# A tile's five matrix stages within three rounds in place of five, and VectorE operands moved to PSUM

### Which function is being tuned?

```python
e = item_emb[uv_adjacency]            # (4096, 64, 128), 100000 items
r = rating_emb[ratings]               # 5 ratings
p = user_emb[nodes]
x = relu(concat([e, r], -1) @ w1 + b1)
x = relu(x @ w2 + b2)
pb = broadcast_to(p[:, None, :], x.shape)
a = relu(concat([x, pb], -1) @ wa1 + ba1)
a = relu(a @ wa2 + ba2)
logits = (a @ wa3 + ba3)[..., 0]
attn = softmax(logits, axis=-1)       # over the 64 neighbours
return einsum('nk,nkd->nd', attn, x)
```

### What does the change do?

Constants set each stage's lag: a tile's l1 runs in the round of its transposes, l2 and a1 in the next, a2 in the one after; the first ScalarE and VectorE reads of `ps_a1` run at the start of that round. The sum of a tile comes 9 rounds after its transposes (11 before). In a round TensorE now goes transposes, l2, logits, broadcast, l1, a2, a1, and the other engines are ordered to match. Softmax, the one-hot rows and the denominators move to other rounds. After the last tile the broadcasts alternate between `ps_bc` and `ps_t`, and the shift of the logits comes before the sum. The rating column and the row mask are copied to PSUM once, and the one-hot comparison, the denominators and the user rows take an operand from there.

```diff
--- before.py
+++ after.py
@@ -51,17 +51,19 @@
 HT = 8
 
 
-LAG_L1, LAG_L2, LAG_A1, LAG_A2 = 1, 2, 3, 4
-LOGIT_DELAY = 2 * QT
+LAG_L1, LAG_L2, LAG_A1, LAG_A2 = 0, 1, 1, 2
+LAG_A1_HI = LAG_A1 + 1
+LOGIT_DELAY = QT + LAG_A2
 LAG_BC = LOGIT_DELAY + 2
 LAG_SUM = LAG_BC + 1
 
 R_PT, R_PCOPY, R_PW, R_PX = 12, 12, 13, 14
-R_USER0, R_USER1 = 15, 4
-R_ONEHOT = 2
-R_DEN_W, R_DEN_T, R_RDEN, R_OUT = 6, 7, 8, 11
-
-H_MAX, H_EXP = 0, 1
+R_USER0, R_USER1 = 15, 6
+R_ONEHOTS = (0, 4, 8, 15)
+R_DEN_W, R_DEN_T, R_RDEN, R_OUT = 3, 5, 6, LAG_SUM
+
+H_MAX = LOGIT_DELAY % QT
+H_EXP = H_MAX + 1
 
 USER_ROWS = 32
...
@@ -185,7 +186,8 @@
         ps_t, ps_l1, ps_l2, ps_a1 = ps("ps_t"), ps("ps_l1"), ps("ps_l2"), ps("ps_a1")
         ps_a2, ps_bc, ps_lg, ps_m = ps("ps_a2"), ps("ps_bc"), ps("ps_lg"), ps("ps_m")
         ps_out = ps_ut = ps_m[:, 0:P]
-        ps_den = ps_m[:, P:P + 1]
+        ps_den, ps_rating = ps_m[:, P:P + 1], ps_m[:, P + 1:P + 2]
+        ps_row = ps_m[:, P + 2:P + 2 + QT]
         ps_uw = ps_m[:, 2 * P:4 * P]
 
 
@@ -237,6 +239,14 @@
         def softmax_live(g, r):
             return not isinstance(g, int) or 0 < softmaxes(g, r) <= TILES // QT
 
+        def drained(g, r):
+
+            return isinstance(g, int) and GT * g + r >= TILES + 1
+
+        def bc_bank(g, r, lag):
+
+            return ps_t if drained(g, r - lag + LAG_BC) and (r - lag) % 2 else ps_bc
+
         def has_x(g):
...
@@ -462,9 +472,21 @@
             def group(g, rounds):
                 part = None
                 for r in range(rounds):
-                    items = has_x(g) and X_FIRST <= r and X_SP + X_ROUND * (r - X_FIRST) < P
-                    if items and (r - X_FIRST) % X_ROUNDS_PER_LOAD == 0:
+                    if live(g, r, LAG_A1_HI):
+                        act.wait_ge(s_a1, done(g, r, LAG_A1_HI))
+                        nc.scalar.activation(a1_hi[:, (r - LAG_A1_HI) % 2, :], ps_a1[:], ACT.Relu
+                                             ).then_inc(s_a1_hi, 1)
+                    if part is not None:
+                        load_items(part, r - 1, 3)
+                    part = None
+                    if has_x(g) and X_FIRST <= r and X_SP + X_ROUND * (r - X_FIRST) < P:
                         part = load_item_offsets(r)
+                    if live(g, r, LAG_L2):
+                        act.wait_ge(s_l2, done(g, r, LAG_L2))
+                        nc.scalar.activation(x2[:, (r - LAG_L2) % X2_SLOTS, :], ps_l2[:],
+                                             ACT.Relu, bias=b2_col[:, 0:1]).then_inc(s_x2, 1)
+                    if part is not None:
+                        load_items(part, r, 0)
                     if r % QT == H_EXP and softmax_live(g, r):
                         act.wait_ge(s_sub, softmaxes(g, r))
                         nc.scalar.activation(expo_hi[:], shifted[:], ACT.Exp)
...
                         act.wait_ge(s_l1, done(g, r, LAG_L1))
                         nc.scalar.activation(x1_hi[:, (r - LAG_L1) % 2, :], ps_l1[:], ACT.Relu
                                              ).then_inc(s_x1_hi, 1)
...
+                    if part is not None:
                         load_items(part, r, 1)
...
                     if r == X_FIRST - 1 and has_x(g):
                         act.wait_ge(s_x_off, g)
                     if live(g, r, LAG_A2):
                         act.wait_ge(s_a2, done(g, r, LAG_A2))
                         nc.scalar.activation(a2[:, (r - LAG_A2) % A2_SLOTS, :], ps_a2[:], ACT.Relu,
                                              bias=ba2_col[:, 0:1]).then_inc(s_a2f, 1)
-                    if items:
-                        load_items(part, r, 3)
+                    if part is not None:
+                        load_items(part, r, 2)
                     if r == R_PCOPY and group_live(g, 0) and group_live(g, -1):
                         act.wait_ge(s_ut, g + 2)
                         copy_user()
...
                                                 rating_s[:], ALU.mult, ALU.add))
+            step(nc.vector.tensor_copy(ps_rating, cst[:, C_RATING:C_RATING + 1]))
+            step(nc.vector.tensor_copy(ps_row, cst[:, C_ROW:C_ROW + QT]))
...
-            def make_onehot(g, q, more):
+            def make_onehot(g, q):
 
                 dve.wait_ge(s_rate, (g + 1) * 16 * QT)
                 nc.vector.tensor_tensor(
                     onehot[:, q % 2, :], rate_raw[:, q, :],
-                    cst[:, C_RATING:C_RATING + 1].broadcast_to([P, TILE]), ALU.is_equal
+                    ps_rating.broadcast_to([P, TILE]), ALU.is_equal
                 ).then_inc(s_onehot, 1)
 
             def user_split(g):
 
                 dve.wait_ge(s_uw, g + 1)
                 nc.vector.tensor_tensor(
-                    user_x[:], ps_uw.rearrange("p (h d) -> p h d", h=2),
+                    ps_uw.rearrange("p (h d) -> p h d", h=2),
+                    ps_uw.rearrange("p (h d) -> p h d", h=2),
                     ba1_all[:].rearrange("p (a d) -> p a d", a=1).broadcast_to([P, 2, D]), ALU.add
                 ).then_inc(s_ux, 1)
                 dve.wait_ge(s_ux, g + 1)
-                nc.vector.tensor_tensor(
-                    user_s[:].rearrange("p h d -> p (h d)"),
-                    user_x[:].rearrange("p h d -> p (h d)"),
-                    cst[:, C_SGN + 1:C_SGN + 2].broadcast_to([P, 2 * D]), ALU.mult
-                ).then_inc(s_us, 1)
+                nc.vector.tensor_scalar(user_s[:].rearrange("p h d -> p (h d)"), ps_uw,
+                                        cst[:, C_SGN + 1:C_SGN + 2], None, ALU.mult
+                                        ).then_inc(s_us, 1)
 
             def user_join(g, half):
 
                 dve.wait_ge(s_us, g + 1)
                 nc.vector.scalar_tensor_tensor(
-                    user_st[:, half, :], user_x[:, half, :], cst[:, C_LO + 1:C_LO + 2],
-                    user_s[:, half, :], ALU.mult, ALU.add).then_inc(s_ust, 1)
+                    user_st[:, half, :], ps_uw[:, D * half:D * half + D],
+                    cst[:, C_LO + 1:C_LO + 2], user_s[:, half, :], ALU.mult, ALU.add
+                ).then_inc(s_ust, 1)
...
+            def shift_logits(count):
+
+                dve.wait_ge(s_lg, count)
+                nc.vector.reduce_max(mx[:], by_edge(ps_lg), axis=AX.X).then_inc(s_max, 1)
+                dve.wait_ge(s_max, count)
+                nc.vector.tensor_scalar(mxb[:], mx[:], ba3_all[:, 0:1], None, ALU.add
+                                        ).then_inc(s_maxb, 1)
+                dve.wait_ge(s_maxb, count)
+                nc.vector.scalar_tensor_tensor(
+                    by_edge(shifted), by_edge(ps_lg), ba3_all[:, 0:1],
+                    mxb[:].rearrange("p (n a) -> p n a", a=1).broadcast_to([P, NPT, DEG]),
+                    ALU.add, ALU.subtract).then_inc(s_sub, 1)
 
             def group(g, rounds):
+                last_tiles = isinstance(g, int) and g == GROUPS
                 for r in range(rounds):
                     has_next = group_live(g, 0) and group_live(g, -1)
                     if live(g, r, 0):
                         dve.wait_ge(s_t, done(g, r, 0))
                         nc.vector.tensor_copy(e[:, r % 2, :], ps_t[:]).then_inc(s_e, 1)
+                    if live(g, r, LAG_A1_HI):
+                        dve.wait_ge(s_a1_hi, done(g, r, LAG_A1_HI))
+                        k = (r - LAG_A1_HI) % 2
+                        nc.vector.scalar_tensor_tensor(a1_lo[:, k, :], ps_a1[:], 0.0,
+                                                       a1_hi[:, k, :], ALU.max, ALU.subtract
+                                                       ).then_inc(s_a1_lo, 1)
+                    if last_tiles and r % QT == H_MAX and softmax_live(g, r):
+                        shift_logits(softmaxes(g, r))
                     if live(g, r, LAG_SUM):
                         dve.wait_ge(s_bc, done(g, r, LAG_SUM))
                         if live(g, r, LAG_SUM + 1):
                             dve.wait_ge(s_sum, done(g, r, LAG_SUM + 1))
-                        nc.vector.tensor_tensor(weighted[:], ps_bc[:],
+                        nc.vector.tensor_tensor(weighted[:], bc_bank(g, r, LAG_SUM)[:],
                                                 x2[:, (r - LAG_SUM) % X2_SLOTS, :], ALU.mult).then_inc(s_mul, 1)
-                    if r % QT == H_EXP and softmax_live(g, r):
-
-                        dve.wait_ge(s_exp, softmaxes(g, r))
-                        nc.vector.scalar_tensor_tensor(
-                            expo_w[:, r // QT % 2, :], ps_lg[:], cst[:, C_LO + 2:C_LO + 3],
-                            expo_hi[:], ALU.mult, ALU.subtract).then_inc(s_expo_w, 1)
-                    if live(g, r, LAG_L1):
-                        dve.wait_ge(s_x1_hi, done(g, r, LAG_L1))
-                        k = (r - LAG_L1) % 2
-                        nc.vector.scalar_tensor_tensor(x1_lo[:, k, :], ps_l1[:], 0.0,
-                                                       x1_hi[:, k, :], ALU.max, ALU.subtract
```

(155 more changed lines are left out.)

### What does the profiler show before the change?

The page is one execution under the profiler, slowest core; times in us unless marked ns, Lnnn a source line. Parts: engine busy times, 40 slices in busy tenths (PEclk is TensorE's granted clock), DMA queues, the critical chain, the costliest instruction groups (busy, mean ns, idle before and its releaser), DMA issues. The chain is left out here.

```text
span 2576.1 us, 50705 instructions
## 1 busy us (share of the span) xinstructions
PE 2430.4 (94%) x9987; PEld 1503.4 (58%) x9987; DVE 2097.9 (81%) x3634; ACT 1437.8 (56%) x2402; POOL 1918.2 (74%) x2022
## 2 busy tenths in 40 slices
PE   5999999999999999999999999999999999999997
PEld 3656566565665555656566565656565665565664
DVE  4878788787888878878788787888887888787887
ACT  2655565555555555555565555655555555555554
POOL 7777777777777777777777777777777777777772
PEclk9999999999999999999999999999999999999998
DMA  3222222222222222222222222222222222222220
GB/s 97 61 61 62 61 56 61 61 61 60 56 61 61 60 60 62 56 60 61 60 61 58 59 61 60 60 62 56 60 62 59 61 57 61 61 61 60 61 57 24
DMA packets 116803, 154.48 MB, mean 60 GB/s; under 512 B 65831, under 2 KB 79086, under 8 KB 116494
## 3 DMA queue, kind: packets, MB, share of 16 engines
q0 software_dynamic: 64576, 132.38, 19.6%
q1 hardware_dynamic: 46094, 18.96, 4.1%
q10 hardware_dynamic: 5952, 1.54, 0.3%
HBM read 150.60 MB, written 2.10 MB: 59 GB/s over the span
## 5 line engine op out<-in xcount | busy, mean ns | idle before, releaser
L401 POOL DMA_INDIRECT gathered<-in_item_emb,idx x2017 | 1916.9, 950 | 615.6 <-issue 604.9
L637 DVE SCALAR_TENSOR_TENSOR a_lo<-ps_a,a_hi 128x512 fp32r<-128x512 f32 x512 | 351.4, 686 | 279.5 <-ACT a_hi L486 277.1
L474 ACT ACTIVATE x_hi<-ps_l 128x512 fp32r<-128x512 f32 x512 | 303.9, 594 | 489.1 <-PE ps_l L790 487.2
L788 PE MATMUL ps_l<-e,w_f 128*128 128x512 f32 x1024 | 543.9, 614 | 10.0 <-DVE x_lo L622 7.4
L820 PE MATMUL ps_a<-x,wa_f 128*128 128x512 f32 x1024 | 523.4, 592 | 2.1 <-DVE a_lo L637 2.1
L480 ACT ACTIVATE x<-ps_l,b_col 128x512 f32<-128x512 f32 x512 | 350.7, 685 | 235.4 <-PE ps_l L714 225.6
L606 DVE COPY e<-ps_t 128x512 f32<-128x512 f32 x512 | 349.5, 683 | 85.4 <-PE ps_t L771 83.3
L790 PE MATMUL ps_l<-onehot,rating_st 128*128 128x512 f32 x512 | 414.6, 810 | 0.0
L622 DVE SCALAR_TENSOR_TENSOR x_lo<-ps_l,x_hi 128x512 fp32r<-128x512 f32 x512 | 350.8, 685 | 76.6 <-ACT x_hi L474 75.3
L822 PE MATMUL ps_a<-ind,user_st 128*128 128x512 f32 x512 | 408.2, 797 | 0.0
L771 PE MATMUL ps_t<-cst,gathered 128*128 128x128 f32 x2017 | 314.5, 278 | 95.8 <-DMA gathered<-in_item_emb,idx 92.4
(11 more groups left out here) (66 smaller groups left out, 2565.3 us busy)
## 6 DMA issues: line engine op xcount, KB each, us to landing
user_rows<-in_user_emb SPq DMA_DIRECT2D x3968, 0.5 KB
gathered_x<-in_item_emb ACTq DMA_DIRECT2D x2976, 0.5 KB
gathered<-in_item_emb,idx POOLq DMA_INDIRECT x2017
gathered_x<-in_item_emb SPq DMA_DIRECT2D x992, 0.5 KB
rate_raw<-in_ratings SPq DMA_DIRECT2D x128, 80.0 KB
idx<-in_edge_idx SPq DMA_DIRECT2D x128, 8.0 KB
x<-in_node_of_edge SPq DMA_DIRECT2D x1, 2048.0 KB, 13.6
out_rows_dram<-out_rows SPq DMA_DIRECT2D x32, 64.0 KB
```

Source lines behind the costliest of these rows:

```text
L401: return nc.gpsimd.indirect_dma_start(out=dst, out_offset=None, in_=table, in_offset=bass.IndirectOffsetOnAxis(ap=index, axis=0))
L637: nc.vector.scalar_tensor_tensor(a1_lo[:, k, :], ps_a1[:], 0.0, a1_hi[:, k, :], ALU.max, ALU.subtract).then_inc(s_a1_lo, 1)
L788: nc.tensor.matmul(ps_l1[:], w1_f[:, 0, :], e[:, t % 2, :], start=True, stop=False)
```

### How fast was the old version?

| | |
|---|---|
| time, median of 3 runs | 2575.14 us |
| profiled execution, time | 2577.94 us |
| profiled execution, span | 2576.1 us |
| TensorE matmul busy | 2430.4 us (94%), 9987 instructions |
| VectorE busy | 2097.9 us (81%) |
| ScalarE busy | 1437.8 us (56%) |
| GpSimd busy | 1918.2 us (74%), 2022 instructions |
| mean busy share of the 16 DMA engines in most slices | 20% |

### What was predicted before the run?

The prediction took GpSimd's 2017 serial gathers to bound the kernel. From 2575.1 us it took off 7.5 us for PSUM operands and 8 us for the tail, giving 2559.6, say 2560 us, range 2553 to 2570.

### What happened to the run time?

Change in run time: +24.7%.

The changed kernel takes 3211.31 us, the median of 5 runs (3210.86 to 3213.60), against 2575.5 us for the one before in the same comparison: ratio 1.2467, 95% interval 1.2451 to 1.2482. It is 636 us slower.

The account below looks back on a forecast made before the run.

Parts of the forecast that it names:

- What paced the kernel before: Whole kernel: GpSimd's 2017 serial gathers set 4.92 us a round, while TensorE needs 4.24 us for one without logits.
- TensorE keeps up in the new order: TensorE's rounds after the change: the four-round cycle was counted at about 18 us, within GpSimd's 19.7 us.
- The rival that was named: TensorE's rounds: copy between a tile's transposes and product stalls TensorE; 0.08 us over pace gives 2600 us; slower: chance 0.07.
- a slack of 0.68 us a round: TensorE's spare time each round under GpSimd's pace, 4.92 - 4.24 us, less 0.2 for logits.
- VectorE operands from PSUM give 7 to 8 us back: GpSimd's gathers: 11 us excess over flat 1.25 us each, about 2 from setup; PSUM operands return 7 to 8 us.
- The tail shortens by 8 us: After the last tile's transposes: 37 us become 28, about 12 to the logits and 16 after; 8 us counted saved.
- the forecast sum of 15.5 us: Whole kernel: total gain expected, 7.5 us from PSUM operands plus 8 us from the tail.

### Why was the prediction wrong?

The forecast was 2560 us (2553 to 2570), faster with a chance of 0.86. Measured: 3211.3 us, 25% slower. The main cause is a wait that the forecast left out: the broadcast matmul, now ahead of l1, waits in every round for VectorE to have read the only PSUM bank that it writes. Two waits come up below. The first is this one, and it is taken away by moving the broadcast matmul to the end of TensorE's round. The second is l1's wait for the copy made in the same round, and it is taken away by letting l1 read the copy of the round before (another tile's rows, with the same work). Step by step:

- **What paced the kernel before: right.** GpSimd's 2017 gathers at about 1.25 us set 4.92 us a round, and TensorE could do a plain round in 4.24 us. With both waits taken away, plain rounds are 4.25 us and GpSimd waits 8.6 us for slots in all, as before (10.7 us).
- **TensorE keeps up in the new order, "about 18 us against 19.7" for four rounds: this step failed, and it is most of the result.** Four rounds take 5.83 + 5.78 + 5.79 + 6.44 = 23.8 us in a stretch of the trace after, and 16 rounds 98.89 us, 6.18 us each. The count isn't written out, but 18 us is TensorE's own work, three rounds of 4.24 us and one of 5.43 with logits: it has no term for the broadcast's second wait, the one for its only PSUM bank to be read. The reader, VectorE's product, runs in the same round behind the copy of the transposes and the a1 split. The main cause of the measured time is that wait: TensorE is idle 637.1 us in front of the broadcast, 1.28 us in a plain round and 1.9 to 2.8 us in one behind the logits. With only the broadcast matmul moved to the end of TensorE's round the kernel took 2659.4 us, 552 us less; with only the product moved to the front of VectorE's round, 2747.5 us. And the kernel before, with nothing changed but its broadcast put behind the transposes, took 3952.2 us. In one round a group, the idle time of 2.80 us is also followed by a fall of the granted clock to 0.50 for 2.6 us (about 52 us in all, an estimate), which the forecast had no term for either.
- **The rival that was named, the copy and l1 of a tile chained within a round: the right kind of loss, with a sixth of the size.** It was held to hide in a slack of 0.68 us a round, less 0.2 for logits. With the first wait gone, it costs 94 us: letting l1 read the copy of the round before took the kernel from 2659.4 to 2565.2 us. A plain round was 4.60 us with the chain and 4.25 without, which is within the slack. The miss is in the other rounds: the one with logits takes 5.44 us, 1.2 more than a plain one of before (0.3 us a round on average, not 0.2), and behind it VectorE reaches the copy late, so that round takes 5.0 to 5.9 us. The average was 5.09 us against GpSimd's 4.92. Leaving out seven eighths of the max and shift of the logits gave back 56 us.
- **VectorE operands from PSUM give 7 to 8 us back: near, as a size, though no run undid these operands alone.** In the kernel without the two waits the last gather starts at 2529.23 us, against 2535.65 before, 6.4 us earlier, and the stretched gathers are gone: none is above 0.96 us from 1000 to 1240 us, where the kernel before has five, of 1.08 to 1.42 us. Two of them, from the trace before:

```profile
1199.04 0.43 DVE L583 TENSOR_TENSOR user_s<-user_x,cst 128x256 fp32r<-128x256 f32 x1
1199.11 1.17 POOL L401 DMA_INDIRECT gathered<-in_item_emb,idx  x1 [0.32 <-issue]
...
1235.87 0.29 DVE L695 TENSOR_TENSOR den_w<-den,cst 128x128 f32<-128x128 f32 x1
1235.89 1.08 POOL L401 DMA_INDIRECT gathered<-in_item_emb,idx  x1 [0.30 <-issue]
```

  Each overlaps a VectorE operation whose two inputs both lie in SBUF, and each such operation has one input in PSUM after the change. Over the whole span the kernel before has 46 gathers above 0.97 us, and its variant with the broadcast behind the transposes, which has the same SBUF operands and a slower pace, has 47; the kernels with the PSUM operands have 1 to 3. From 60 us on there are 41 in the kernel before, and every one overlaps an operation whose inputs all lie in SBUF: the one-hot comparison, `user_s`, `user_st` or `den_w`. So the forecast, which named the user rows alone, had only some of the sources. The gathers above 0.97 us take some 11 us less in the kernel without the two waits, but its typical gather is 0.947 us against 0.944, for a reason that stays open, and the busy time falls by 1916.9 - 1910.2 = 6.7 us. The Trainium skill, page "GPSIMD Engine Reference", section "Specifications", says that GpSimd shares its SBUF interfaces with VectorE and contends with VectorE instructions with two SBUF inputs; the trace agrees with it in these rows.
- **The tail shortens by 8 us: right.** From the last transposes to the end it is 29.0 us without the two waits against 37.2, that is 8.2 us (28 us were worked out). With only the first wait gone, and every operand the right one, it is 30.0 us, and in the change as made 32.6 us.

So the forecast sum of 15.5 us was a fair one for the pipeline that the change would have been without its two new waits: that kernel's profiled span is 2576.1 - 2563.2 = 12.9 us shorter, 4.7 us up to the last transposes (2534.19 against 2538.90) and 8.2 us in the tail. By time it is 0.5% faster (ratio 0.9947). The change as made never reaches that regime, because TensorE and VectorE hold each other.

### What carries over to other kernels?

When stages are moved closer together, list for every instruction on the pacing engine both waits: for its inputs, and for its output buffer to be read. For each, find where the releasing instruction stands in its own engine's round; if it stands behind something that needs this round's result, there is a loop within the round, and if it is longer than the pace so far, its length is the new round time. Here a small matmul with a single PSUM bank (0.23 us from its start to the next) cost 552 us in a gap ahead of the large ones, and waited 2.6 us in all at the end of the round, where its wait has been served. Average a whole group of rounds before comparing it with the pace: with plain rounds of 4.60 us, under the pace of 4.92, the kernel was still 3% slower, as the rounds with and behind the logits brought the average to 5.09. A dependence in front of a pipelined matmul can hide from the idle column, so compare the distance of the same instruction from round to round.

### What did the runs show of the hardware that was not expected?

Gathers on GpSimd are stretched, from 0.94 us to as much as 1.42 us, beside VectorE operations whose inputs all lie in SBUF, and only some of them: 41 from 60 us on in the kernel before, against 1 to 3 in the whole span of any kernel with one input in PSUM. In the kernel after, the granted clock of TensorE fell to 0.50 for 2.6 us behind an idle time of 2.80 us, and it was 1.00 in the rounds with idle times of 1.28 to 2.26 us.

With the broadcast at the end of the round, the wait for the copy shows in TensorE's rows in another place than expected: 408.5 us of it stand at the weight loads and 140.7 us at the matmuls, and a plain round is only 0.36 us longer (4.60 against 4.24).
